# Graph adjacency in HBM: filled by scatters that add cells, in place of records sorted by block and one-hot matmuls

### What does this kernel compute?

```python
for i in range(3):
    msg = H[src] * edge_weight[:, None]
    Hn = segment_sum(msg, dst, num_segments=3125) @ Wn[i].T + bn[i]
    Hs = H @ Ws[i].T + bs[i]
    H = elu(Hn + Hs) if i < 2 else Hn + Hs
x = layernorm(x + H)
# attention: 8 heads of 32, softmax over the edges of one dst
h = (x @ W.T).reshape(n, 8, 32)
alpha = leaky(h[src] . a_src + h[dst] . a_dst + (relu(edge_attr @ edge_W.T + edge_b) . h[dst]))
out = segment_sum(h[src] * softmax_by_dst(alpha), dst)
x = layernorm(x + out + bias)
```

### What was edited?

A zeroed matrix of 10038528 cells in HBM (18 transfers of the same SBUF tile) takes the edge weights by GpSimd's indirect DMA with addition, one weight to a cell, 392 scatters of 128 weights. Equal pairs (dst, src) among the 1024 edges of a group are found first: TensorE broadcasts the keys, DVE compares each column's keys with those of that column and of the later ones, and TensorE sums the weights of equal pairs; the last edge of equal ones carries the sum, the others go to spare cells. A group's scatters wait for the group before to have landed. Behind the search all edges are ranked by the whole dst (32 windows of 128) in one pass of a histogram and a running table, before the hops. The sort by pair, the sort by low digit, the one-hot block products and the ranking beside the hops are gone. The one scatter of records that is left is spread over the hops. ScalarE's copies of the transposed features now wait for the zeroing to be done.

```diff
-        rows_pair = dram("rows_by_pair", [P * NS, REC])
-        rows_low = dram("rows_by_low_digit", [P * EC, REC])
         rows_dst = dram("rows_by_dst", [P * NCD, REC])
-        adj = dram("adjacency", [NBK + TRASH, P, SW])
+        adj = dram("adjacency", [CELLS, 1])
...
+        def clear(eng, i):
+            eng.dma_start(adj[i * P * FILL:(i + 1) * P * FILL, :].rearrange("(p c) o -> p (c o)", p=P),
+                          zeros[:, :]).then_inc(s_zero, 16)
...
+            sp.wait_ge(s_adj, 16 * EC)
+            sp.wait_ge(s_place, GROUPS)
+            sp.wait_ge(s_upd, U // 2 * GROUPS)
+            sp.wait_ge(s_tab, U // 2 * GROUPS + 1)
...
-                        t = a_t[:, q % NA, 0:width(g)]
-                        b = w * SG + 2 * g
-                        if g < NG - 1:
-                            sp.dma_start(t.rearrange("p (b c) -> p b c", b=2),
-                                         adj[b:b + 2, :, :].rearrange("b p c -> p b c")).then_inc(s_a[q % NA], 16)
-                        else:
-                            sp.dma_start(t, adj[b, :, 0:TAIL]).then_inc(s_a[q % NA], 16)
+                        sp.dma_start(a_t[:, q % NA, 0:width(g)], tile_of(g, w)).then_inc(s_a[q % NA], 16)
...
+            pool.wait_ge(s_blank, 5)
+            for i in range(FILLS // 3):
+                clear(pool, i)
...
+            for i in range(FILLS // 3, FILLS):
+                clear(pool, i)
+            pool.wait_ge(s_fill, 2 + 16)
             pool.wait_ge(s_rec, 6)
+
+            pool.wait_ge(s_zero, 16 * FILLS)
+            for t in range(GROUPS):
+                for c in range(t * U, t * U + U):
+                    if c == 0 or c % U == U - 1 and c + 1 < EC:
+                        pool.wait_ge(s_left, 2 * (c + 1) // U + 2)
+                        pool.wait_ge(s_ptot, (c + 1) // U + 1)
+                    if c and c % U == 0:
+                        pool.wait_ge(s_adj, 16 * c)
                     pool.indirect_dma_start(
+                        out=adj, in_=total[:, c:c + 1],
                         out_offset=bass.IndirectOffsetOnAxis(ap=place[:, 0, c:c + 1], axis=0),
+                        in_offset=None, compute_op=ALU.add).then_inc(s_adj, 16)
+            pool.wait_ge(s_place, GROUPS)
+            for c in range(EC):
+                pool.wait_ge(s_amm, BEATS[int(c * DST_BEAT)])
                 pool.indirect_dma_start(
+                    out=rows_dst, in_=rec[:, c, :],
                     out_offset=bass.IndirectOffsetOnAxis(ap=place[:, 1, c:c + 1], axis=0),
+                    in_offset=None).then_inc(s_fine, 16)
             pool.wait_ge(s_fine, 16 * EC)
...
+            def key_rows(t, p, cold):
+                if not cold:
+                    pe.wait_ge(s_dup, U * t - U)
+                pe.wait_ge(s_kst, t + 1)
+                for j in range(U):
+                    i = pe.transpose(pair_rows(p)[:, j * P:(j + 1) * P], kst[:, p, j:j + 1].broadcast_to([P, P]), identf[:, :])
+                i.then_inc(s_row, 1)
+
+            def pair_sums(t, p, cold):
+                pe.wait_ge(s_dup, U * t + U)
+                if not cold:
+                    pe.wait_ge(s_ptot, t - 1)
+                pe.nop(nofuse=True)
+                for f in range(U):
+                    for j in range(f + 1):
+                        at = found_at(j) + (f - j) * P
+                        i = pe.matmul(pair_totals(p)[:, 3 * f:3 * f + 3], found[:, p, at:at + P],
+                                      w_parts[:, bass.ds(t * U + j, 1), :].rearrange("p c k -> p (c k)"),
+                                      start=j == 0, stop=j == f, skip_group_check=True)
+                i.then_inc(s_tot, 1)
+
             products = first_products()
+            key_rows(0, 0, True)
+            for t in range(UP):
+                key_rows(t + 1, (t + 1) % 2, t == 0)
+                pair_sums(t, t % 2, t < 2)
+                for _ in range(4):
                     next(products, None)
             for _ in products:
                 pass
+            with pe.Fori(U, GROUPS // 2) as t:
+                key_rows(2 * t + 1, 1, False)
+                pair_sums(2 * t, 0, False)
+                key_rows(2 * t + 2, 0, False)
+                pair_sums(2 * t + 1, 1, False)
+            pair_sums(GROUPS - 1, 0, False)
+
+            def count(t, p, first, last=False):
+                pe.wait_ge(s_lo, t + 1)
+                for j in range(U):
+                    i = pe.matmul(bank[1][0:HI, 0:LOK], ohhi[:, bass.ds(t * U + j, 1), :].rearrange("p c k -> p (c k)"),
+                                  ohlo[:, p, j, :], start=first and j == 0, stop=last and j == U - 1, skip_group_check=True)
+                i.then_inc(s_hist, 1)
+
...
+            def spread(t, s, n, cold):
+                h, rows = bank[3 + s][0:HI, :], bank[5 + s]
+                if cold:
+                    pe.wait_ge(s_exc, 2)
+                else:
+                    pe.wait_ge(s_hiTs, n - 1)
+                pe.nop(nofuse=True)
+                for j in range(4):
+                    i = pe.matmul(h[:, j * P:(j + 1) * P],
+                                  ohhi[:, bass.ds(t * U + 4 * s + j, 1), :].rearrange("p c k -> p (c k)"),
+                                  identb[:, :], start=True, stop=True, skip_group_check=True)
+                i.then_inc(s_hiT, 1)
+                yield
+                if not cold:
+                    pe.wait_ge(s_rank, n - 1)
+                    pe.nop(nofuse=True)
+                for j in range(4):
+                    for part, eye in ((hi_d, ident_w), (lo_d, identb)):
+                        col = part[:, bass.ds(t * U + 4 * s + j, 1), 0:1].rearrange("p c k -> p (c k)")
+                        i = pe.matmul(rows[:, j * P:(j + 1) * P], col.broadcast_to([P, P]), eye[:, :],
+                                      start=part is hi_d, stop=part is lo_d, skip_group_check=True)
+                i.then_inc(s_drow, 1)
+                yield
+
+            def rank_step(t, p, first, last=False):
+                for s in range(2):
+                    n = 2 * t + s
+                    pe.wait_ge(s_hiTs, n + 1)
+                    if not first:
+                        pe.wait_ge(s_rank, n - 1)
+                    ahead = iter(()) if last and s else spread(t + s, 1 - s, n + 1, first and s == 0)
+                    for half in range(2):
+                        pe.wait_ge(s_tab, U // 2 * t + 2 * s + half + 1)
+                        for j in (2 * half, 2 * half + 1):
+                            pe.matmul(bank[7 * s][:, j * LOK:(j + 1) * LOK], ohhiT[:, 4 * s + j, :],
+                                      table[:, half, :], start=True, stop=True, skip_group_check=True).then_inc(s_look, 1)
+                        if s == 0 and half == 0:
+                            pe.wait_ge(s_lo, GROUPS + t + 1)
+                            pe.nop(nofuse=True)
+                        for j in (2 * half, 2 * half + 1):
+                            c = t * U + 4 * s + j
+                            i = pe.matmul(bank[2][0:HI, 0:LOK], ohhi[:, bass.ds(c, 1), :].rearrange("p c k -> p (c k)"),
+                                          ohlo[:, p, 4 * s + j, :], start=False, stop=False, skip_group_check=True)
+                        i.then_inc(s_upd, 1)
+                        next(ahead, None)
+
...
+            act.wait_ge(s_fill, 2 + 16)
+            act.wait_ge(s_zero, 16 * FILLS)
+            act.wait_ge(s_rec, 6)
             for k, (w, n) in enumerate(ahead_x):
                 act.wait_ge(s_xt, k + 1)
                 nc.scalar.copy(xT[:, :, w * P:(w + n) * P],
-                               bank[3 + k % 2][:, :].rearrange("p (q e) -> p q e", q=2)[:, :, 0:n * P]).then_inc(s_xT, 1)
...
+            def stage(t, p):
+                v.tensor_copy(kst[:, p, :], key_f[:, bass.ds(t * U, U)]).then_inc(s_kst, 1)
+
+            def find_pairs(t, p, cold, last=False):
                 if not cold:
+                    dve.wait_ge(s_tot, t - 1)
+                    dve.wait_ge(s_left, 2 * t - 2)
+                dve.wait_ge(s_row, t + 1)
+                if not last:
+                    stage(t + 2, p)
                 for j in range(U):
+                    n = (U - j) * P
+                    v.scalar_tensor_tensor(out=found[:, p, found_at(j):found_at(j) + n], in0=pair_rows(p)[:, j * P:U * P],
+                                           scalar=key_f[:, bass.ds(t * U + j, 1)], in1=not_before[:, 0:n], op0=ALU.is_equal,
+                                           op1=ALU.mult, accum_out=left[:, p, j:j + 1]).then_inc(s_dup, 1)
+                dve.wait_ge(s_dup, U * t + U)
+                v.scalar_tensor_tensor(out=to_cell[:, p, :], in0=left[:, p, :], scalar=1.0, in1=cell[:, bass.ds(t * U, U)],
+                                       op0=ALU.is_equal, op1=ALU.mult).then_inc(s_left, 1)
+                dve.wait_ge(s_left, 2 * t + 1)
```

(205 more changed lines are left out.)

909 lines of the change are left out of this document (198 added, 711 removed).

### Where does the old version spend its time?

How to read it: one execution, slowest core, us unless ns; L and a number is a source line. 1 busy time by engine, 2 the same in 40 slices (tenths; PEclk the granted TensorE clock), 3 DMA queues, 4 the chain that set the end, 5 groups by cost and what they waited for, 6 DMA issues and landing times.

```text
span 2948.9 us, 46957 instructions
## 1 busy us (share of the span) xinstructions
PE 2442.4 (83%) x9072; PEld 1545.8 (52%) x9073; DVE 1768.4 (60%) x4455; ACT 993.6 (34%) x2847; POOL 2007.0 (68%) x1919
## 2 busy tenths in 40 slices
PE   7999976577777777999999999999777776755993
PEld 6888853255555554444444444444455555544772
DVE  7765558788888883005791001011577777777888
ACT  3222221166667672000000010000133333336994
POOL 4777777788888886540376666555177777766995
PEclk9999998799999898999999999999888888887997
DMA  4000010155555555554354444445277777775983
GB/s 131 3 4 3 3 25 3 51 168 173 170 173 173 169 176 176 149 163 132 111 139 135 135 115 132 134 130 161 59 223 217 217 220 217 218 215 164 271 265 110
DMA packets 425668, 415.56 MB, mean 141 GB/s; under 512 B 85386, under 2 KB 411489, under 8 KB 424929
## 3 DMA queue, kind: packets, MB, share of 16 engines
q1 hardware_dynamic: 367681, 348.28, 37.7%
q0 software_dynamic: 57888, 66.23, 9.6%
HBM read 247.08 MB, written 167.17 MB: 140 GB/s over the span
## 4 chain that ended last, share of the span: by engine, by line
PE 52%; POOL 30%; issue 9%; DVE 4%; DMA 4%; ACT 1%; SPq 0%; ACTq 0%; POOLq 0%; DVEq 0%
PE psum L1006 26%; POOL rows_by_low_digit L652 10%; POOL gath L698 9%; PE psum L1126 7%; POOL rhot L666 7%; PE psum L780 6%; POOL rows_by_pair L642 5%; DMA gath<-gat_rows,rec 3%; PE psum L765 3%; PE psum L995 2%; PE psum L843 2%; PE psum L756 1%; PE psum L1003 1%; PE psum L784 1%; PE psum L921 1%
## 5 line engine op out<-in xcount | busy, mean ns | idle before, releaser
L684 POOL DMA_INDIRECT rows_by_dst<-rec,place x392 | 385.7, 984 | 361.3 <-PE psum L1006 278.2
L921 PE MATMUL psum<-rhot,lw 128*128 128x256 f32 x1440 | 401.7, 428 | 167.1 <-POOL rhot L666 135.5
L1006 PE MATMUL psum<-a_t,acc 128*128 128x512 f32 x1200 | 527.7, 595 | 11.3 <-DMA a_t<-adjacency 11.3
L698 POOL DMA_INDIRECT gath<-gat_rows,rec x416 | 401.0, 964 | 189.3 <-issue 111.2
L652 POOL DMA_INDIRECT rows_by_low_digit<-rec,place x392 | 394.5, 1006 | 156.7 <-issue 90.9
L642 POOL DMA_INDIRECT rows_by_pair<-rec,place x392 | 385.7, 984 | 153.7 <-issue 126.3
L921 PEld LDWEIGHTS psum<-rhot,lw 128*128 128x128 f32 x1440 | 290.5, 212 | 278.8 <-POOL rhot L666 162.4
L1006 PEld LDWEIGHTS psum<-a_t,acc 128*128 128x128 f32 x1200 | 228.8, 191 | 282.5 <-issue 279.8
L1715 DVE SCALAR_TENSOR_TENSOR merged<-merged,same_of,psum 128x256 f32<-128x256 f32 x720 | 316.4, 477 | 89.0 <-PE psum L921 80.6
L1212 ACT ACTIVATE lw<-lhot,recs_pair 128x128 f32<-128x128 bf16 x720 | 228.6, 388 | 172.4 <-DVE lhot L1698 102.8
L1081 PE MATMUL psum<-x,acc 128*128 x832 | 259.3, 459 | 5.1 <-DVE acc L1941 4.4
(11 more groups left out here) (364 smaller groups left out, 3350.2 us busy)
## 6 DMA issues: line engine op xcount, KB each, us to landing
a_t<-adjacency SPq DMA_DIRECT2D x450, 256.0 KB, 2.7
adjacency<-merged SPq DMA_DIRECT2D x721, 128.0 KB, 1.7
gat_h_by_edge<-gath SPq DMA_DIRECT2D x104, 528.0 KB, 4.1
gath<-gat_h_by_edge SPq DMA_DIRECT2D x104, 528.0 KB, 4.6
gath<-gat_rows,rec POOLq DMA_INDIRECT x416
rows_by_pair<-rec,place POOLq DMA_INDIRECT x392
rows_by_low_digit<-rec,place POOLq DMA_INDIRECT x392
rows_by_dst<-rec,place POOLq DMA_INDIRECT x392
```

The lines of the kernel that those rows point to most:

```text
L684: pool.indirect_dma_start(out=rows_dst, in_=rec[:, c, :], out_offset=bass.IndirectOffsetOnAxis(ap=place[:, 0, c:c + 1], axis=0), in_offset ...
L698: pool.indirect_dma_start(out=gath[:, g % 4, c % 4, :], out_offset=None, in_=hh_dram, in_offset=bass.IndirectOffsetOnAxis(ap=rec_i[:, c, 0 ...
L921: pe.matmul(bank[j % 4][:, 0:SW], lw[:, p, j, :], rhot[:, p, j, :], start=True, stop=True).then_inc(s_bmm, 1)
L1006: i = pe.matmul(sums[b], table_g[:, w, b * P:(b + 1) * P], a_t[:, q % NA, 0:width(g)], start=k == 0 and g < OWN_GROUPS and w == 0, stop=w ...
```

### How fast was the old version?

| | before |
|---|---|
| median of 3 runs | 2949.3 us (2944.27 to 2953.66) |
| profiled execution | 2950.62 us, its span 2948.9 us |
| TensorE matmul busy | 2442.4 us (83%) |
| VectorE busy | 1768.4 us (60%) |
| ScalarE busy | 993.6 us (34%) |
| GpSimd busy | 2007.0 us (68%) |
| HBM read, written | 247.08 MB, 167.17 MB |

### Faster or slower?

Faster: a run takes 4.2% less time than it did.

The changed kernel takes 2828.12 us (median of 8 runs, 2825.69 to 2831.17) against 2954.33 us (2944.27 to 2955.38) of the kernel before: a ratio of 0.9579, with a 95% interval of 0.9567 to 0.9590. That is 126 us less, 2.7 times the 47 us that were forecast; the time lies inside the stated range of 2815 to 2985 us, near its lower end.

What follows compares the result with a forecast made beforehand. Preparation ahead of the hops was taken to bound the kernel: zeroing to about 150 us, search to near 570, histogram 75, ranking 455. Hops start near 1100 in place of 1147 us, about 47 us less: 2902 us, range 2815 to 2985.

Steps and rivals of the forecast that it cites:

- the ranking and scatters taken out of the hops: Beside the hops: the hops are full of matmuls, so the DVE ranking leaving them was off the path; nothing given.
- the price of the search for equal pairs: Preparation: about 8.2 us a group on DVE, 377 us for 46 groups, plus some 45 us of wedged products.
- the products that TensorE wedges in: Products wedged between the 46 search groups left: some 45 us more; search ends near 570 us.
- The forecast's own price: Search compares on DVE: about 1 ns a column and 0.22 us fixed, over 4608 columns in eight compares.
- the stop: Start: TensorE stands at feature transposes, whose copies wait for zeroing, 125 us long, done at about 150 us; charged in full.
- the histogram: Preparation, in the ranking stage ahead of the hops: about 75 us.
- the ranking: Ahead of the hops: 9.3 us a group, 455 us for 49 groups; hops start near 1100 us.
- table lookups: In the ranking, on TensorE: 258 ns of busy time each, taken to stay near that at 128 columns.
- the wider terms on DVE: In the ranking: wider DVE terms counted in the estimate of 9.3 us a group.
- the adding scatters are hidden: Preparation: 0.98 us each plus a landing per group, about 540 us from 150 us, ending near 700 us, hidden.

Runs made afterwards that it cites:

- Products that kept the clock at 0.99 up to the ranking's start: Changed kernel plus unread TensorE products in the last 32 search groups and ahead of, within and behind the histogram; 2838.60 us, ratio 0.9622.
- the run that issued them together: Changed kernel with all 18 zeroing transfers issued only after the small weights have landed; 2807.96 us, ratio 0.9511.
- the filling products: Changed kernel plus twelve unread 128x512 bf16 products in each of the last 32 search groups; 2827.74 us, ratio 0.9580.

### Why was the prediction right in its way and wrong in its size?

**The main cause of the gain.** The preparation ahead of the hops got shorter. The first load of the matrix comes at 1029.6 us where it came at 1147.4, 117.8 of the 121.7 us by which the profiled spans differ; the forecast had 47. Before, the start and the sorts filled the time to 575 us, and the block stage, whose one-hot products are gone, the 572 us from there to the hops; now the start and the search for equal pairs end at 520.3 us, and a histogram and one ranking take 509 us more. The hops took 943 us in place of 944 and the attention 854 in place of 858. The forecast put the gain there, and gave nothing for the ranking and scatters taken out of the hops: right, since DVE's work beside the hops fell from 236 to 74 us without effect on them.

**The step that failed: the price of the search for equal pairs.** The forecast gave a group of the search 8.2 us on DVE, 377 us for 46 groups, and 45 us to the products that TensorE wedges in: 422 us. Measured: 338.8 us for these 46 groups (181.5 to 520.3 us), 83 us less. That DVE sets the pace was right: with TensorE's sums taken four times over, 92 us more of its work, the kernel took 2827.74 us, the same, and with compares of two columns in place of up to eight the search got 120 us shorter. Two terms were too large:

- The group takes 7.2 us (230.9 us for 32 groups without wedged products), 46 us less over 46 groups. The forecast's own price, 1 ns a column and 0.22 us a compare, gives 6.4 us for the eight compares; no row stands behind the other 1.8 us. The compares took 6.0 us and the small steps about 1.2. The compares came out below their price because consecutive ones start closer than their records are long (1.21 us apart, 1.28 us long), and the accumulator's read lies within the next one.
- The products cost about 7 us in place of 45 (14 groups beside them took 7.7 us each, 7.2 without). TensorE, with broadcasts and sums, is busy for only 102 of 231 us in the search alone, so most of them went into its idle time.

The Trainium skill ("VectorE: DVE Perf Modes", section "The DRAIN you can't avoid") says that a Vector instruction doesn't start until the pipeline of the one before is empty, unless it isn't held. The trace has the second case: each compare starts some 0.07 us ahead of its forerunner's recorded end.

**The sum, term by term** (forecast, measured): the stop to 150 us, 181.5; the search 422, 338.8; the histogram 75, 81.7; the ranking 455, 427.6. Together 1102 us against 1029.6: search and ranking were 111 us shorter than forecast, the stop and the histogram 38 us longer. The ranking came out at 8.7 us a group in place of 9.3, although its table lookups, which the forecast took to stay near 258 ns, cost 305 (238.8 us for 784): TensorE filled the stage (425.37 of 427.60 us), and the wider terms on DVE, for which the forecast raised its price, did not set the pace.

**Wrong in cause: the stop at the start.** The forecast had TensorE stand to 150 us, until the 40 MB of zeroes were written, since the copies of the features wait for them. It stood to 181.5 us, and not for the zeroing: the first adding scatter, which waits for the zeroes, started at 136.0 us, while TensorE waited for its weight matrices. One short-column load held SyncE's queue for 64 us beside the zeroing, the first matrix and 48 small copies went out next, and only then the other six, up to 177 us. The search's first group too started only at 122 us, after DVE had stood 91.0 us for a load of that queue. With the zeroing put behind the small loads the kernel took 2807.96 us; with the matrices put ahead of the small copies and the zeroing left as it was, 2804.95 us, and the search went on at 158 us. So some 23 us of the stop were the order of one queue. How much of the rest the zeroing cost by sharing the DMA engines is not shown: no run leaves it out.

The Trainium skill ("DMA: Bandwidth & Descriptors", section "Queues, rings and completion order") says that each DMA engine serves its queues in turn and drains a whole packet of one before it goes to the next. The rows agree in kind: the same load was held 64.11 us beside the zeroing and 1.99 us ahead of it. No run here looks inside the engines.

**Right by luck: the adding scatters are hidden.** The forecast took 0.98 us a scatter from the plain ones and had them end near 700 us. They take 1.54 us each, 0.30 us apart, and the last starts at 970.8 us and lands some 55 us ahead of the hops: some 270 us later than forecast, and hidden only because search and ranking took longer still. With compares of two columns the ranking was over at 907 us, but the hops started at 971.5 us, behind the last scatter, and the kernel took 2772.13 us: of 120 us won in the search, 58 reached the hops.

**Open.** The ranking ran at a granted clock of 0.50 (1.2 GHz), the old one at 1.00 (2.4 GHz). Products that kept the clock at 0.99 up to the ranking's start did not keep it in the ranking, so what the half clock costs is not known; the old ranking's tables were narrower, so that the two don't compare as wholes. The weight loads of the lookups, the same in both, had the same mean, 318 ns, and 181.1 and 181.2 us in all: they at least did not get longer.

### What carries over to other kernels?

Price work wedged into an engine's waits by what of it does not fit into them, which may be next to nothing: here that was 38 us of an error of 83. Give every part of a group's price a row of its own; what is added without one (1.8 us a group here) is a guess times the number of groups. Price a row of like instructions by the distance of their starts, not by their recorded lengths. When a long transfer of little urgency is issued first, look at the queue of the small loads beside it, and at its order, before blaming the transfer's own consumers. Before work is called hidden, take its pace from its own kind of instruction: here a scatter that adds single words took 1.54 us where one that writes records took 0.96.

### What did the runs show of the hardware that was not expected?

- A GpSimd scatter of 128 single words with addition took 1.54 us on the engine; the scatters of whole records took 0.96 us in the same kernel and 0.98 to 1.01 us in the one before. Whether the addition or the single words make the difference no run separates.
- 40 MB of zeroes from SBUF to HBM ran at 413 GB/s, with the DMA engines' share at 0.99, in the run that issued them together (20 to 125 us).
- The clock stayed at 0.50 for 427 us of a ranking in which TensorE was recorded busy all the time, also when it had come from 0.99. Between 605 and 610 us of that run TensorE was busy 2.93 of 5 us at 0.87, and from 610 us on the clock was 0.50. The old ranking held 1.00 throughout, at the same busy share.
- The search kept its pace at either clock: at 0.86 (400 to 520 us, with the filling products) and at 0.50 without them, the kernel took the same 2828 us.
